# GpSimd's two fills of ones moved ahead of its rstd power steps

**Profiler page.** How to read it: one execution, slowest core, us unless ns; L and a number is a source line. 1 busy time by engine, 2 the same in 40 slices (tenths; PEclk the granted TensorE clock), 3 DMA queues, 4 the chain that set the end, 5 groups by cost and what they waited for, 6 DMA issues and landing times.

```text
span 516.5 us, 9318 instructions
## 1 busy us (share of the span) xinstructions
PE 414.2 (80%) x2952; PEld 329.5 (64%) x2952; DVE 269.5 (52%) x981; ACT 217.8 (42%) x484; POOL 203.3 (39%) x326
## 2 busy tenths in 40 slices
PE   0628366799888998989898897789899999999724
PEld 0216244566666666667575665678799999999612
DVE  5895624345456556565665654466633434343334
ACT  1065323255555455554553342275344343434202
POOL 5701100001221244445543446567775454545500
PEclk9977867699999999999997976899999999999955
DMA  8999175546444354555542002736788777777189
GB/s 304 418 417 374 62 180 127 124 112 136 107 127 111 92 123 96 139 141 145 145 119 49 24 17 66 249 114 191 202 259 246 216 245 220 236 225 232 46 217 280
DMA packets 62530, 89.52 MB, mean 173 GB/s; under 512 B 5969, under 2 KB 53009, under 8 KB 60433
## 3 DMA queue, kind: packets, MB, share of 16 engines
q1 hardware_dynamic: 57712, 79.15, 52.1%
q0 software_dynamic: 4544, 9.38, 5.4%
q10 hardware_dynamic: 224, 0.40, 0.2%
HBM read 47.68 MB, written 41.22 MB: 172 GB/s over the span
## 4 chain that ended last, share of the span: by engine, by line
PE 59%; DVE 19%; DMA 8%; issue 5%; SPq 4%; ACT 3%; POOL 1%; POOLq 0%; ACTq 0%
PE banks L1308 13%; PE banks L1299 12%; PE banks L1205 6%; PE banks L1185 4%; PE banks L1168 3%; PE banks L1180 3%; DMA max_rows<-max_row 3%; PE banks L1191 2%; SPq L373 2%; DVE scratch L714 2%; DMA qk_parts_list<-qk_parts 2%; PE banks L1149 1%; PE banks L1284 1%; ACT xn L555 1%; DVE qk_parts L785 1%
## 5 line engine op out<-in xcount | busy, mean ns | idle before, releaser
L796 DVE TENSOR_REDUCE neg_blk<-banks 128x6 f32<-128x768 f32 x64 | 61.3, 957 | 97.8 <-PE banks L1185 97.7
L495 POOL DMA_INDIRECT expert_out<-scratch,target x78 | 74.9, 960 | 55.5 <-DVE target L1001 39.6
L620 ACT ACTIVATE scratch<-banks,wpack 128x256 f32<-128x256 f32 x156 | 61.2, 476 | 75.4 <-PE banks L1299 75.1
L585 ACT ACTIVATE probs<-banks 128x768 f32<-128x768 f32 x64 | 51.9, 810 | 83.0 <-PE banks L1191 82.3
L1308 PEld LDWEIGHTS banks<-wpack,scratch 128*128 128x128 f32 x624 | 75.3, 192 | 4.9 <-ACT scratch L620 3.2
L1308 PE MATMUL banks<-wpack,scratch 128*128 128x128 f32 x624 | 76.3, 275 | 2.7 <-DVE scratch L990 2.7
L1299 PE MATMUL banks<-scratch,wpack 128*128 128x256 f32 x312 | 75.5, 386 | 0.0
L481 POOL DMA_INDIRECT expert_rows<-rows,slot x64 | 63.1, 986 | 23.1 <-issue 17.1
L1299 PEld LDWEIGHTS banks<-scratch,wpack 128*128 128x128 f32 x312 | 57.3, 194 | 6.4
L1205 PE MATMUL banks<-probs,v_sb 128*32 128x256 f32 (+1 forms) x512 | 57.9, 350 | 2.8 <-ACT o_sb L590 2.8
L990 DVE TENSOR_TENSOR scratch<-banks,wpack 128x256 f32<-128x256 f32 x39 | 16.6, 425 | 77.2 <-PE banks L1308 77.2
(11 more groups left out here) (220 smaller groups left out, 686.7 us busy)
## 6 DMA issues: line engine op xcount, KB each, us to landing
wpack<-in_wpack SPq DMA_DIRECT2D x39, 578.0 KB, 4.0
expert_rows<-wpack SPq DMA_DIRECT2D x1, 16640.0 KB, 43.6
qk_parts_list<-qk_parts SPq DMA_DIRECT2D x48, 256.0 KB
q_st<-qk_parts_list SPq DMA_DIRECT2D x32, 192.0 KB, 3.4
k_st<-qk_parts_list SPq DMA_DIRECT2D x32, 192.0 KB, 4.5
scratch<-expert_rows SPq DMA_DIRECT2D x39, 130.0 KB, 3.3
scratch<-expert_out SPq DMA_DIRECT2D x16, 256.0 KB, 5.3
x_res<-in_x SPq DMA_DIRECT2D x8, 256.0 KB, 6.6
```

Of the source, the lines that this page charges most:

```text
L495: eng.indirect_dma_start(out=d_y, out_offset=bass.IndirectOffsetOnAxis(target[:, i % YBUF, h:h + 1], 0), in_=yw[:, i % YBUF, h, :], in_off ...
L585: eng.activation(probs[:, v % 2, :, :], t_pair[:, :, 0:384], ACT.Exp).then_inc(exp_done, 1)
L620: last = eng.activation(g_sb[:, i % 2, f, :], h_banks(i, f), ACT.Gelu_apprx_tanh, bias=wpack[:, i % WBUF, PACK - FC + f:PACK - FC + f + 1])
L796: eng.tensor_reduce(neg_blk[:, n % 2, s, :, :], s_pair[:, :, 0:384].rearrange("p a (b c) -> p a b c", b=3), X, ALU.max, negate=True).then_ ...
```

**Starting point.**

- time before: 518.63 us, median of 3 runs (515.85 to 523.59)
- the profiled execution: 518.27 us, its span 516.5 us
- mean granted TensorE clock: 0.905
- PE busy: 414.2 us, 80%
- DVE busy: 269.5 us, 52%
- ACT busy: 217.8 us, 42%
- POOL busy: 203.3 us, 39%
- chain that ended last, by engine: PE 59%, DVE 19%, DMA 8%, issue 5%
- of it DVE scratch L714, the normalization: 2%

**Computes.**

```python
x = x + conv_gate(group_norm(x))                 # x: 16 images, 128 channels, 16x16
t = to_tokens(x)                                 # 16 x 256 tokens of 128
t = t + causal_attention(layer_norm(t))          # 8 heads of 16
t = t + top2_of_8_experts_mlp(layer_norm(t))     # 128 -> 512 -> 128, gelu

def group_norm(v):        # 32 groups of 4 channels x 256 positions, for every image
    m, s = mean(g), var(g)
    return (g - m) / sqrt(s + 1e-5)

def conv_gate(xf):        # softmax over positions, two matrices, sigmoid: channel weights
    p = softmax(wq_r . xf)
    ch_weight = sigmoid(w_up @ (wv_r @ xf @ p))
    ch_out = xf * ch_weight
    q = softmax(mean over positions of (wq_l @ ch_out))
    return ch_out * sigmoid(q @ (wv_l @ ch_out))
```

**Patch.** The two fills go from behind the four power steps to ahead of the wait for the variance. Their sizes, values and the semaphore that follows them are as before.

```diff
             eng.memset(zeros, 0.0).then_inc(zero_done, 1)
+            eng.memset(f32(k_st[:, :, :, :]).rearrange("p a b c -> p (a b c)"), 1.0)
+            eng.memset(v_sb[:, :, :, :, :].rearrange("p a b c d -> p (a b c d)"), 1.0).then_inc(pads_set, 1)
 
             eng.wait_ge(c_varsum, 1)
             for b in range(0, B, RSTD_STEP):
                 part = slice(b, b + RSTD_STEP)
                 eng.tensor_tensor(g_rstd[:, part], g_var[:, part], minus_half[:, part], ALU.pow).then_inc(c_rstd, 1)
 
-            eng.memset(f32(k_st[:, :, :, :]).rearrange("p a b c -> p (a b c)"), 1.0)
-            eng.memset(v_sb[:, :, :, :, :].rearrange("p a b c d -> p (a b c d)"), 1.0).then_inc(pads_set, 1)
```

**Effect.** Run time went down by 0.7%.

| | before | after |
|---|---|---|
| median of 22 runs each | 519.61 us | 516.80 us |
| lowest to highest | 515.85 to 526.75 us | 512.71 to 519.69 us |
| ratio, with its 95% interval | | 0.993 [0.9903, 0.9957] |
| the profiled execution, and its span | 518.27 us, 516.5 us | 518.13 us, 516.4 us |
| mean granted TensorE clock of it | 0.905 | 0.897 |

The ratio is a gain of 0.7%: of 519.6 us that is 3.6 us, between 2.2 and 5.0. The two medians by themselves are 2.8 us apart, which lies in the same interval. The two profiled executions happen to be equally long, so their spans show nothing of it; the stretches inside them do.

What follows compares the result with a forecast made beforehand. VectorE was taken to set the pace where the change acts. 5.3 us out of the normalization minus 0.7 us for the casts gives 4.6 us, all reaching the end: 514.0 us, range 509.5 to 518.5.

Steps and rivals of the forecast that it cites:

- 5.3 us out of the normalization: In the normalization, two VectorE instructions held by the fills fall to 0.40 us, removing 3.29 and 1.99 us.
- GpSimd's power steps, which stand behind the fills now, aren't delayed by them: On GpSimd ahead of the power steps, fills end at 13.97 us within idle time lasting until 15.35 us: no delay.
- Statistics aren't held: At the fills' new place, VectorE's statistics run unhindered, as two aggregations did in 0.23 us during the fill of zeros.
- The strongest way to the other side: Fills hold up the statistics: the chain loses 5.95 us there against 5.3 us gained, time 519.3 us; no separate chance given.
- The casts are held and cost 0.7 us: VectorE's casts at 12.90 us may be held until 13.97 us, partly hidden by the group matmul; delay 0.7 us.
- All of it reaches the end: After the maxima, one PE and VectorE chain without its own deadline passes the whole 4.6 us to the kernel's end.

**Why the prediction was right, and the one term that was mis-sized.**

The forecast was 514.0 us, 4.6 us under the 518.63 us then known of the kernel before, in a range of 509.5 to 518.5. Measured were 516.80 against 519.61 us, a ratio of 0.993 and so 3.6 us of gain (2.2 to 5.0; the medians alone are 2.8 us apart). The time lies in the range, the direction was right, and within 2% had been given 0.95.

**The main cause.** The gain is 5.3 us taken out of the normalization, less about 1.3 us that the moved fills cost through the casts. While GpSimd fills a tile in SBUF, a VectorE instruction from SBUF to SBUF of the kind of the normalization stands still until the fill ends. (The normalization is 16 VectorE instructions, one for each image.) The kernel before met that twice in the normalization, where everything waits for VectorE: two of 16 instructions lasted 3.691 and 2.393 us instead of 0.40. After the change all 16 last 0.404 to 0.414 us and the whole takes 5.26 instead of 10.53 us. Taken one by one: with only the fill of the keys moved it took 7.25 us; with each fill done twice in the old place 16.4 us, and the kernel 6.0 us longer (ratio 1.0116 [1.0081, 1.015]); with the fills given to ScalarE 5.26 us, and the kernel 6.3 us shorter (0.9878 [0.983, 0.9926]). The Trainium skill, "SBUF — State Buffer", section "Who interferes with whom", has this as a rule: VectorE and GpSimd share one pair of SBUF ports, which an instruction holds to its end; copies, casts and `tensor_scalar` can take it in their two-port modes, an instruction with at most one SBUF input outside of these modes never does, and one with two SBUF inputs meets only a GpSimd instruction that reads SBUF. For the fills the traces agree as to who is held and who isn't. They don't agree for GpSimd's power steps, which read and write SBUF for 1.05 to 1.14 us each: nine instructions of the normalization ran beside them at 0.404 to 0.413 us, so there the measurement decides.

**5.3 us out of the normalization.** Right: 10.53 to 5.26 us.

**GpSimd's power steps, which stand behind the fills now, aren't delayed by them.** Right: the fills ended at 13.63 us (13.97 had been forecast), ahead of the variance at 15.26 us.

**Statistics aren't held.** Right, though it had been argued from one pair of aggregations only: the 16 instructions of the statistics lasted 0.393 to 0.428 us, most of them beside the fills. The strongest way to the other side, 519.3 us, rested on the opposite, a hold of all statistics.

**The casts are held and cost 0.7 us.** This is the term that was mis-sized. The mechanism was right (two of VectorE's casts, between the statistics and the variance, lasted 1.90 and 1.86 us, until the fill's end), but the cost is 1.3 us and not 0.7: with the casts moved behind the variance, and all else as after the change, the variance was written at 13.96 instead of 15.26 us. The prediction took the distance from a trace of the kernel before in which the third load of images happened to be taken up at 8.03 us, so that the casts stood at 12.90 us and little of the fill was left to wait for. In six of eight traces of this case (two of each kernel and four variants) that load was taken up at 6.64 to 7.20 us, and the casts, where they kept their place, then start at 11.5 to 12.1 us. The changed kernel can't use the early load: its normalization started at 16.60 and 16.62 us with the third load at 6.94 and at 8.22 us, while the kernel before started it at 15.06 us with the early load and at 16.43 with the late one. So the maxima, the next step of VectorE, start 3.7 us sooner where the load is early in the kernel before, and 5.1 us sooner where it is late (26.96 against 21.88 us); there the start of the normalization moved by only 0.2 us, and even 0.7 was too much. The 3.6 us measured fit the early load, but how often each came in the timed executions isn't known.

**All of it reaches the end.** In agreement with the times, within their intervals, but not shown closely. Against the kernel before with the early load, the local shifts are 3.7 us, 4.8 us (the pooled vector is formed at 31.35 us with the fills on ScalarE, against 36.19) and 6.4 us (at 42.57, with the fills doubled). They stand against 3.6, 6.3 and 6.0 us of time, each uncertain by 1.4 to 2.5 us. It doesn't hold for each single execution. In one pair of traces the lead shrank from 4.0 to 1.1 us between 288 and 329 us, behind a longer stretch at half the TensorE clock, and the spans were 0.1 us apart. In a second pair it fell from 3.9 us at the last score matmul to 3.1 at the first expert matmul and 1.2 at the last, and the spans were 0.9 us apart. Both traced executions of the changed kernel (518.13 and 517.92 us) were above its median of 516.80, and both of the kernel before (518.27 and 518.84 us) under its median of 519.61, so they show less than the usual gain. Whether a part of the lead is lost to the clock because of the shift stays open.

**What to carry to other kernels.**

An engine that nobody waits for can still hold one that everybody waits for: look in the trace for one instruction that lasts several times as long as its siblings and ends with another engine's instruction. When such work is moved, list what the held engine does in the new place by kind and not by name: here the statistics, the copy out of PSUM and the small two-input operation passed beside the fill, and only plain copies between SBUF tiles were held, so that moving four of them behind the variance, or giving the fills to an idle ScalarE, starts the normalization 1.3 or 1.5 us sooner. That the whole kernel gains by this over the changed one isn't shown by its time: the intervals overlap. And take arrival times of loads from more than one trace before a distance to them goes into a sum.

**What the runs showed of the hardware.**

- A held instruction doesn't always keep the next one from starting: the casts began at 11.81 and 11.92 us and lasted 1.90 and 1.86 us, both until the fill's end, and the third began at 13.70 us. In the normalization it did: the held instruction began at 19.3 us, and no other until 23.0 us. Where two are held at once, the stall is the wait for the fill once, not the sum of the long instructions.
- In the kernel before, nine instructions of the normalization ran between 16.4 and 19.3 us at 0.406 us each, although GpSimd's power steps, of 1.1 us each and reading and writing SBUF, filled that time. Only the fills of 2560 and 4096 elements held it, not an operation on 4 elements that lasts 1.1 us.
- ScalarE filled the same tiles with a copy of a broadcast one in 3.60 and 2.32 us, where GpSimd took 3.50 and 2.22. Both had ended at 10.72 us, before the first cast at 11.57 us, so beside them ran only statistics, which GpSimd's fills don't hold either; whether a fill by ScalarE would hold a cast, this run doesn't show. The Trainium skill says in the section named above that ScalarE never waits for anyone; this run agrees, as far as its fill of 3.60 us was hardly longer than GpSimd's although GpSimd's fill of zeros ran beside it from 6.19 to 8.01 us.
